# Operand rows of the attention scores at a pitch of eight, one placing DMA for both row tiles, and new order tables

**Trace summary.** The page is one execution under the profiler, slowest core; times in us unless marked ns, Lnnn a source line. Parts: engine busy times, 40 slices in busy tenths (PEclk is TensorE's granted clock), DMA queues, the critical chain, the costliest instruction groups (busy, mean ns, idle before and its releaser), DMA issues.

```text
span 514.4 us, 12569 instructions
## 1 busy us (share of the span) xinstructions
PE 467.6 (91%) x4432; PEld 312.1 (61%) x4432; DVE 390.3 (76%) x1125; ACT 355.9 (69%) x909; POOL 188.4 (37%) x362
## 2 busy tenths in 40 slices
PE   5446999998999998999999999998999999999994
PEld 2324556754445655657687556666764666797784
DVE  3638988699799899975799899865887678547354
ACT  2212857776666878789677688995686779877953
POOL 7850000261102183253132242533223547734633
PEclk9567999999999999999999999999999999999998
DMA  6163210013210021120000100020000000000001
GB/s 163 46 218 99 79 45 4 26 51 86 68 29 8 15 64 33 40 59 11 13 2 15 52 24 3 7 60 19 4 13 12 1 2 3 0 2 1 11 2 31
DMA packets 27202, 18.21 MB, mean 35 GB/s; under 512 B 8333, under 2 KB 26885, under 8 KB 27013
## 3 DMA queue, kind: packets, MB, share of 16 engines
q1 hardware_dynamic: 22101, 13.14, 9.5%
q10 hardware_dynamic: 5040, 4.27, 2.7%
HBM read 5.58 MB, written 1.05 MB: 13 GB/s over the span
## 4 chain that ended last, share of the span: by engine, by line
PE 61%; DVE 16%; ACT 8%; issue 4%; SPq 3%; POOL 3%; DMA 2%; ACTq 2%; POOLq 0%; DVEq 0%
PE psum L1030 9%; PE psum L1372 5%; PE psum L1349 5%; PE psum L1083 5%; PE psum L1142 4%; PE psum L1110 4%; ACT EX L1526 3%; PE psum L1389 3%; PE psum L1132 3%; PE psum L1285 3%; PE psum L1129 3%; DVE nmax L1778 3%; DVE nmax L1783 2%; DVE Y_rest L1939 2%; PE psum L1400 2%
## 5 line engine op out<-in xcount | busy, mean ns | idle before, releaser
L1526 ACT ACTIVATE EX<-psum 128x1024 f32<-128x1024 f32 (+1 forms) x128 | 117.8, 976 | 8.4 <-PE psum L1116 4.9
L1783 DVE TENSOR_REDUCE nmax<-psum 128x2 f32<-128x768 f32 (+1 forms) x96 | 77.5, 861 | 12.3 <-PE psum L1089 12.0
L1778 DVE TENSOR_REDUCE nmax<-psum 128x4 f32<-128x616 f32 (+1 forms) x80 | 67.6, 876 | 9.9 <-PE psum L1083 9.6
L1083 PE MATMUL psum<-K,Q 48*128 48x154 bf16 (+4 forms) x512 | 52.7, 275 | 11.4 <-DMA K<-parts 6.8
L993 POOL TENSOR_TENSOR GP<-REST,xrs 128x512 f32<-128x512 f32 (+1 forms) x48 | 32.7, 704 | 41.1 <-DVE xrs L2012 24.2
L1110 PE MATMUL psum<-Q,K 51*128 51x512 bf16 (+3 forms) x320 | 44.0, 316 | 4.0 <-DMA Q<-mrows 1.5
L1427 ACT COPY pvraw<-psum 128x512 f32<-128x512 f32 x32 | 18.6, 583 | 34.9 <-PE psum L1142 24.9
L1609 ACT ACTIVATE REST<-psum,nxmax 128x154 f32<-128x154 f32 x96 | 36.2, 393 | 9.1 <-DVE nxmax L2007 8.3
L928 POOL TENSOR_SCALAR rstd_rest<-moments_rest 128x2 f32<-128x2 f32 x32 | 8.0, 249 | 88.6 <-DVE moments_rest L1826 88.1
L1083 PEld LDWEIGHTS psum<-K,Q 48*128 48x128 bf16 x512 | 21.0, 95 | 30.7 <-issue 20.5
L1142 PE MATMUL psum<-EX,V 128*32 128x256 f32 (+3 forms) x512 | 37.8, 435 | 0.0
(11 more groups left out here) (333 smaller groups left out, 1184.5 us busy)
## 6 DMA issues: line engine op xcount, KB each, us to landing
Q<-xparts SPq DMA_DIRECT2D x48, 64.0 KB
Q<-parts SPq DMA_DIRECT2D x42, 64.0 KB
K<-parts SPq DMA_DIRECT2D x42, 64.0 KB
X<-in_x SPq DMA_DIRECT2D x4, 256.0 KB, 3.0
Q<-in_L_xattn_Wkv ACTq DMA_DIRECT2D x1, 1024.0 KB, 5.8
Q<-mrows SPq DMA_DIRECT2D x64, 6.0 KB
K<-xkparts SPq DMA_DIRECT2D x48, 19.2 KB
out<-XB_rest SPq DMA_DIRECT2D x6, 128.0 KB, 1.8
```

The lines of the kernel that those rows point to most:

```text
L1083: last = mm(to[:, r, at:at + n], Q6[a][p, b % 2, 2 * g + jj, P * q:P * q + P], K6[a][p, b % 2, 2 * g + jj, 0:n], start=True, stop=bool(a))
L1526: drains(nc.scalar.activation(dst, src, ACT.Exp), key)
L1778: last = vec.tensor_reduce(nmax[:, :, :, q], src[:, :, 0:2 * n].rearrange("p r (j k) -> p r j k", j=2), AX.X, ALU.max, negate=True)
L1783: last = vec.tensor_reduce(nmax[:, :, jj, q], src[:, :, at:at + P * (q + 1)], AX.X, ALU.max, negate=True)
```

**Old kernel.**

| what | value |
|---|---|
| time, median of 3 runs | 515.88 us (514.33 to 516.07) |
| the profiled execution's own time | 516.09 us |
| its span | 514.4 us |
| mean granted TensorE clock | 0.97 |
| PE busy | 467.6 us (91%) |
| DVE busy | 390.3 us (76%) |
| ACT busy | 355.9 us (69%) |
| POOL busy | 188.4 us (37%) |
| chain that ended last | PE 61%, DVE 16%, ACT 8%, issue 4%, SPq 3%, POOL 3%, DMA 2%, ACTq 2% |

**Reference program.**

```python
def _L0_attn_ref(x, W_qkv, q_scale, k_scale, W_out):
    q, k, v = jnp.split(jnp.einsum('bsd,de->bse', x, W_qkv), 3, axis=-1)
    q, k = _layernorm(q, q_scale), _layernorm(k, k_scale)
    # q, k, v reshaped to (B, S, 16, 8)
    scores = jnp.einsum('bshd,bthd->bhst', q / jnp.sqrt(Hd), k)
    attn = jax.nn.softmax(jnp.where(future, finfo.min, scores), axis=-1)
    return jnp.einsum('bhst,bthd->bshd', attn, v).reshape(B, S, D) @ W_out

def _L0_xattn_ref(q, k, v, ...):      # k = v = ctx_1024, 154 rows
    # qh, kh, vh: 16 heads of 8 features
    attn = softmax(qh kh^T / sqrt(8)); return (attn vh) @ Wo + bo

x = _layernorm(x + _L0_attn_ref(x, ...))
x = _layernorm(x + _L0_xattn_ref(x, ctx_1024, ctx_1024, ...))
x = _layernorm(x + _L0_ffn_ref(x, ...))     # 8 gated experts
x = _layernorm(x + _L1_attn_ref(x, ...))    # linear attention
x = _layernorm(x + _L1_xattn_ref(x, ctx_1024, ...))
x = _layernorm(x + _L1_ffn_ref(x, ...))
```

**Change tried.** A feature's six slots now lie at a pitch of eight partitions, over all 128 partitions, so that one DMA places a slot for both halves; the scores contract all 64 rows of a half. The maxima of a turn go into rows 6, 30, 54 and so on of `Q6` by one DMA instead of two. These rows and the seventh rows have to be zero when the scores are made: `Q6` is cleared by memsets on GpSimd ahead of its first use, and by one DMA for each later batch and side. The shares of the placing DMAs are dealt out anew, the load of the second batch's x is issued earlier, and `MERGE` and `BANK_OF` are new. Left out below: the rest of the two tables, and the places where a pair of semaphores becomes one and its counts follow.

```diff
@@ -35,11 +35,16 @@
 Q_PARTS = [0, 0, 0, 1, 1, 2]
 K_PARTS = [0, 1, 2, 0, 1, 0]
 SLOTS = len(Q_PARTS)
-SPLIT_ROWS = SLOTS * HD
-MAX_ROW = SPLIT_ROWS
-ST_ROWS = MAX_ROW + 3
+ROW_STEP = 8
 TILE = P // 2
 R = range(2)
+MAX_ROWS = slice(SLOTS, P, 3 * ROW_STEP)
+
+
+def shares(w, y):
+
+    parts_ = (Q_PARTS, K_PARTS)[w]
+    return [(s, parts_[s]) for s in sorted(range(SLOTS), key=lambda s: parts_[s])[y::2]]
 DVE_BLOCKS, ACT_BLOCKS = (0, 1), (2, 3)
@@ -327,31 +332,31 @@
 MERGE = (
-    "rrrrrwwrrrlrrlluurrrrrlsssssssssssrrrluuttttstlluussspptststtpuussltvssppttssuutttps"
...
+    "rrrrrrrrrlrlwwrrurrrrllsssssuuuvssssssrrtttttsssupsptsttsttpuulllssslspptststtpwuuss"
...
 )
 BANK_OF = (
-    "024613570246134602460246023456406240162406240624501624065206423602456042560246023456"
...
+    "024613570246124602456740246023460462043620462064230164206420642301642306420624067246"
...
 )
@@ -447,12 +452,20 @@
             t = TURN[b, a, g]
             return TURNS[t - 2] if t >= 2 else None
-        def placement(b, a, r, w, s, part):
+        def placement(b, a, w, s, part):
             n = C if a and w else S
-            to = (Q6, K6)[w][a][TILE * r + s:TILE * r + SPLIT_ROWS:SLOTS, b % 2, :, 0:n]
-            parts_ = (xkparts if w else xparts)[:, part, 0:n] if a else parts[:, w, part, :]
-            return to, parts_[TILE * r:TILE * r + TILE, :]
+            to = (Q6, K6)[w][a][s:P:ROW_STEP, b % 2, :, 0:n]
+            return to, (xkparts if w else xparts)[:, part, 0:n] if a else parts[:, w, part, :]
+
+        def clearing(b, a):
+
+            zeros = VXR[CR:32, :, :].rearrange("p g c -> p (g c)").bitcast(BF16)
+            return (Q6[a][MAX_ROWS, b % 2, :, :].rearrange("p (o j) t -> p o (j t)", o=4),
+                    zeros.rearrange("p (o n) -> p o n", o=1).to_broadcast([6, 4, 2 * S]))
+
+        def placed_until(b):
+            return 16 * (2 * SLOTS * (b + 1) + max(0, b - 1))
         def parity(b, a, g):
             return TURN[b, a, g] % 2
@@ -714,6 +726,7 @@
             load_x(0)
             sp.dma_start(wqkv, L0_attn_W_qkv).then_inc(qkv_loaded, 16)
+            load_x(1)
             for name, vec in (("q_scale", L0_attn_q_scale), ("k_scale", L0_attn_k_scale)):
                 for y in range(2):
                     sp.dma_start(col(name)[64 * y:64 * y + 64, :], head_column(
@@ -740,47 +753,42 @@
             assert len(early) == N_EARLY
             for dst, src in early:
                 sp.dma_start(dst, src, allow_slow_non_contiguous=True).then_inc(early_loaded, 16)
-            def place_self(b, r, w):
-
-                if b == 0 and r:
+            def place_self(b, y, w):
+
+                if b == 0 and y:
                     return
                 if b < 2:
-                    sp.wait_ge((zeros_ready, late_zeros_ready)[b], 1)
-                else:
+                    sp.wait_ge((zeros_ready, late_zeros_ready)[b], 1 if b else 1 + w)
+                elif y == w == 0:
                     filled(sp, (b - 2, "ST", 0, NQ - 1, T_UNITS[0] - 1))
-                for part in range(3):
+                    sp.dma_start(*clearing(b, 0)).then_inc(qk_placed, 16)
+                for s, part in shares(w, y):
                     sp.wait_ge(part_ready[0][part], 2 * b + 1 + w)
-                    for s, slot_part in enumerate((Q_PARTS, K_PARTS)[w]):
-                        if slot_part == part:
-                            sp.dma_start(*placement(b, 0, r, w, s, part)).then_inc(qk_placed[r], 16)
-
-            def place_cross(b, r, w):
+                    sp.dma_start(*placement(b, 0, w, s, part)).then_inc(qk_placed, 16)
+
+            def place_cross(b, y, w):
                 if b == 0:
                     sp.wait_ge(late_zeros_ready, 1)
-                    filled(sp, (0, "wM", SETUP_PRODUCTS - 1))
-                elif b >= 2:
+                    sp.wait_ge(cross_rows_ready, 1)
+                elif b >= 2 and y == 0 and w:
                     filled(sp, (b - 2, "ST", 1, NQ - 1, T_UNITS[1] - 1))
-                for part in range(3):
+                    sp.dma_start(*clearing(b, 1)).then_inc(cross_placed, 16)
+                for s, part in shares(w, y):
                     sp.wait_ge(part_ready[1][part], 2 * b + 2 - w)
-                    for s, slot_part in enumerate((Q_PARTS, K_PARTS)[w]):
-                        if slot_part == part:
-                            sp.dma_start(*placement(b, 1, r, w, s, part)).then_inc(cross_placed[r], 16)
+                    sp.dma_start(*placement(b, 1, w, s, part)).then_inc(cross_placed, 16)
             def mT(b, a, g):
                 if b or g:
-                    sp.wait_ge(max_placed[a], 32 * (NQ * b + g))
+                    sp.wait_ge(max_placed[a], 16 * (NQ * b + g))
                 drained(sp, (b, "mT", a, g))
-                for r in R:
-                    p = TILE * r + MAX_ROW
-                    sp.dma_start(Q6[a][p:p + 3, b % 2, 2 * g:2 * g + 2, :].rearrange(
-                        "p j t -> p (j t)"), mrows[24 * r:24 * r + 24, parity(b, a, g), :]
-                        ).then_inc(max_placed[a], 16)
+                sp.dma_start(Q6[a][MAX_ROWS, b % 2, 2 * g:2 * g + 2, :].rearrange(
+                    "p j t -> p (j t)"), mrows[:, parity(b, a, g), :]).then_inc(max_placed[a], 16)
             def out_product(b, a):
                 if a == 0 and b + 2 < B:
@@ -801,7 +809,6 @@
                         sp.dma_start(eb[E * m:E * m + E, m, :], L0_ffn_expert_b
                                      ).then_inc(eb_loaded, 16)
-            load_x(1)
             work = {"place": place_self, "xplace": place_cross, "mT": mT, "out": out_product,
                     "store": store, "wT": wT}
             for b, what, *at in steps:
@@ -859,24 +866,20 @@
             pool.wait_ge(consts_ready, 1)
             pool.wait_ge(wqkv_ready, 1)
-            for r in R:
-                nc.gpsimd.memset(words(K6[0][TILE * r + 32:TILE * r + TILE, 0, :, :]),
-                                 TWO_ONES).then_inc(zeros_ready, 1)
-                pool.wait_ge(zeros_ready, r + 1)
+            for w, value in enumerate((0.0, TWO_ONES)):
+                nc.gpsimd.memset(words((Q6, K6)[w][0][:, 0, :, :]), value).then_inc(zeros_ready, 1)
+                pool.wait_ge(zeros_ready, w + 1)
             step(nc.gpsimd.memset(cT[:, :, :], 0.0))
             nc.gpsimd.memset(eb[:, :, :], 0.0).then_inc(first_zeros_ready, 1)
             pool.wait_ge(first_zeros_ready, 1)
+            step(nc.gpsimd.memset(words(K6[1].rearrange("p b h t -> p (b h) t")), 0.0))
+            step(nc.gpsimd.memset(K6[1].rearrange("p b h t -> p (b h) t").bitcast(F32)[
+                :, :, 0:C // 2], TWO_ONES))
             def late_zeros():
-                for r in R:
-                    step(nc.gpsimd.memset(words(K6[0][TILE * r + 32:TILE * r + TILE, 1, :, :]),
-                                          TWO_ONES))
-                step(nc.gpsimd.memset(words(K6[1].rearrange("p b h t -> p (b h) t")), 0.0))
-                for r in R:
-                    step(nc.gpsimd.memset(
-                        K6[1][TILE * r + 32:TILE * r + TILE, :, :, :].rearrange(
-                            "p b h t -> p (b h) t").bitcast(F32)[:, :, 0:C // 2],
-                        TWO_ONES))
+                pool.wait_ge(qk_normed, 1)
+                for w, value in enumerate((0.0, TWO_ONES)):
+                    step(nc.gpsimd.memset(words((Q6, K6)[w][0][:, 1, :, :]), value))
                 step(nc.gpsimd.memset(VXR[:, :, :], 0.0))
                 for j in range(4):
                     step(nc.gpsimd.memset(
@@ -975,6 +978,8 @@
                     k, m = place[(b, "wM", n)]
                     pool.wait_ge(bank_filled[k], m + 1)
+                    nc.gpsimd.memset(words(Q6[1].rearrange("p b h t -> p (b h) t")), 0.0
+                                     ).then_inc(cross_rows_ready, 1)
                     nc.gpsimd.memset(XP, 0.0).then_inc(pads_ready, 1)
             def sums(b, h, u):
@@ -1071,15 +1076,14 @@
                 if a == b == u == g == 0:
                     pe.wait_ge(consts_ready, 1)
                 if u == g == 0:
-                    for r in R:
-                        pe.wait_ge((cross_placed if a else qk_placed)[r], 16 * QK_DMAS * (b + 1))
+                    pe.wait_ge(cross_placed if a else qk_placed, placed_until(b))
                 key = (b, "S", a, g, u)
                 fill(key)
                 to = pair(key)
                 for at, jj, q in PIECES[a][u]:
                     n = C if a else P * (q + 1)
                     for r in R:
-                        p = slice(TILE * r, TILE * r + SPLIT_ROWS)
+                        p = slice(TILE * r, TILE * r + TILE)
                         last = mm(to[:, r, at:at + n], Q6[a][p, b % 2, 2 * g + jj, P * q:P * q + P],
                                   K6[a][p, b % 2, 2 * g + jj, 0:n], start=True, stop=bool(a))
                     for e in (() if a else (1, 0)):
@@ -1429,17 +1433,15 @@
             def flat(t):
```

(58 more changed lines are left out.)

**After the run.** The kernel now needs 2.5% less time.

The changed kernel takes 502.65 us (median of 4 runs, 501.62 to 503.8), the kernel before 515.98 us in the same session, 13.3 us less by the medians. The ratio of the times is 0.9753 with a 95% interval of 0.9722 to 0.9785. (The ratios in this document are not the quotients of the two medians; the two differ by up to 0.2%.) The profiled execution's span fell from 514.4 to 500.2 us.

What follows compares the result with a forecast made beforehand. It took TensorE to bound the kernel from 110 to 320 us. 516 us less 2 (start), 2 (maxima) and 1 (tables) gave 511 us, between 504.5 and 516.5.

Steps and rivals of the forecast that it cites:

- I take 2 us off the start: Before the first scores: three K placements instead of six on ScalarE's queue, about 0.65 us each, save 2 us.
- I allow them 1 us: New order tables: their effect can't be derived from rows; with less issue time to plan for, 1 us saved.
- The strongest way to the other side: Between 110 and 320 us: new tables open TensorE waits of 8 us; with 4 us saved, 520 us; slower had 0.16.
- What the change does to DMA issue can hardly be seen: From 110 to 320 us: TensorE bounds the kernel, busy 98.71 and 104.53 us of two 105 us stretches; no saving counted.
- 2 us from one DMA for the maxima instead of two: A turn's maxima: issue falls from 1.59 to about 0.8 us; TensorE's weight loads lost 4.2 us in 9 waits; 2 us saved.
- 64 rows instead of 48 or 51 cost nothing: Scores' matmuls: contracting 64 rows should leave their time, taken to follow the columns.
- The clearing DMAs and memsets hide: GpSimd, idle enough, clears 4,096 words a partition more; clearing DMAs of batches 2 and 3 hide behind full TensorE work.

**Why the prediction was wrong: the start and the tables were sized far too low.**

The prediction took three savings off 516 us, 2 us at the start for fewer DMA issues, 2 us for the placed maxima and 1 us for the new order tables, and came to 511 us, between 504.5 and 516.5. The kernel took 502.65 us, 13.3 us less than before. The direction was right, the size was not. **The main cause of the outcome is two gains of about equal size. Everything but the new tables brings 6.0 us of span (ratio 0.9881), all ahead of the first exponential: GpSimd's clears no longer stop VectorE's norms, the projections behind the norms ran at a higher clock, and half as many K placements are issued ahead of the first scores. The new order tables, which pay only with half as many placing DMAs, bring the ratio from 0.9881 to 0.9753, another 6.6 us.**

- *"I take 2 us off the start."* This term failed: the first scores came 7.07 us earlier (28.91 instead of 35.98 us). What it counted, the six K placements on ScalarE's queue, it sized rightly: 3.91 us became 2.11 and the landing 2.75 became 2.42, 2.1 us together. It left out what stands ahead of them. 2.47 us came from a line of the diff that the prediction does not mention: GpSimd waits for the first norm before it clears. In the trace before, four norms of VectorE took 3.78 us while GpSimd cleared; in the changed kernel they take 1.11 us. The other 2.47 us came between the copy of the second batch's x and the end of its projections, whose copies stand ahead of the K placements in ScalarE's order; the projections took 3.33 instead of 5.45 us, at a mean granted clock of 0.95 (20 to 24 us) instead of 0.50 (24 to 28 us). What raised the clock stays open.
- The Q placements on ScalarE's queue became shorter too (4.87 to 2.57 us), and it looks as if the K placements stood behind them. The traces speak against it: in seven of the eight kernels measured, the first K issue starts 0.10 us behind the end of the last projection (in the eighth 0.65 us), and the Q issues had ended 0.7 to 4.1 us before that end. In the changed kernel without GpSimd's wait, with the Q placements halved but most of the projections at the lower clock, the way from the copy of x to the first K issue still took 6.21 us, against 6.53 us in the kernel before. At the higher clock, six Q issues would have come into play: 4.87 us from 20.38 us would end at 25.25, behind the projections at 24.28 us (an estimate from the two traces). So the shorter Q issues are a condition of the gain, not a term of it.
- The wait and the fewer DMAs each help alone, and a little more together. With the wait alone added to the kernel before, the first scores came at 32.7 us, 3.3 us earlier, and the time fell by 2.3 us (0.9956). With the wait taken out of the changed kernel, they came at 33.3 us, 2.7 us earlier than before, and 1.0% or about 5 us were lost against the changed kernel. With both they came 7.1 us earlier. The mean granted clock from 20 to 24 us was 0.95, 0.94 and 0.86 in the three kernels that had both, and 0.50 in the five others, each in the one execution traced; so a part of what they gained together is the clock.
- *"I allow them 1 us"*, for the new tables: this term failed too. They are worth 6.6 us with the new rows (0.9881 to 0.9753). In the spans it is 8.2 us: 1.9 us ahead of the first exponential, 5.8 us between the first and the last, and 0.5 us behind. Of the 5.8 us against the kernel before, 2.5 us is idle time of TensorE (348.4 less 336.6 busy, against 342.6 less 333.3), and 3.3 us is busy time; which moves of steps did it stays open.
- *The strongest way to the other side*, that the new tables open waits of TensorE and the kernel takes 520 us: this did not happen, but the mechanism is real. With the old rows and the new tables the kernel took 4.0% more, and with the new rows, the new tables and 24 placing DMAs a batch and side instead of 12 it took 3.5% more than before. In the latter the scores waited 6.4, 3.9 and 5.9 us for rows that DMAs of 0.64 us of issue each had yet to place, and the granted clock fell to 0.50 with each of the three waits. Half the issues is what makes the new order pay; the prediction treated the two as separate terms of a sum.
- *"What the change does to DMA issue can hardly be seen"* from 110 to 320 us, where TensorE is full: for the old order it held, since that kernel with the new rows is 348.4 us from first to last exponential, the same as before. For the new order it is wrong: with twice the placing DMAs the same stretch took 25.7 us more, and two of the three waits, 6.4 and 3.9 us, lie between 110 and 320 us.
- *2 us from one DMA for the maxima instead of two*: not settled. With two DMAs put back the time rose by 0.3% and the span by 0.9 us, within the overlap of the intervals. The waits for the maxima did fall, from 4.2 to 0.4 us on the weight loads of the transposed scores. The working was loose as well: nine waits at 0.5 us make 4.5 us, and no row says why 2 of them should be saved.
- *64 rows instead of 48 or 51 cost nothing*: it held. The scores' matmuls have a median of 237 ns in both kernels, the transposed ones 332 ns.
- *The clearing DMAs and memsets hide*: no wait for them is among TensorE's longest. GpSimd's later clears hide only because they wait for the norms, though; without that wait the kernel took the 1.0% more that is told above.

The rule for two transfers to halves of the partitions in the Trainium skill, "DMA: Bandwidth & Descriptors", section Rules for kernel authors, is not to split them but to use one transfer over 128 partitions. The runs agree and give the price: with every placing DMA split into halves the changed kernel took 6.1% longer, and on SyncE's queue three issues over all partitions took 1.84 us at the start where six over halves took 4.16 us in the kernel before.

**What to carry to other kernels.**

Follow an engine's DMA issues as work on its own queue, and ask what ends last ahead of them before crediting what became shorter: here the halved K issues gave 1.8 us, while the halved Q issues ahead of them ended before the projections did in both kernels and are no part of the 7.1 us. Read an order table and the latency that it was made for as one change: the new order gained 6.6 us with 12 placing DMAs a batch and side and lost far more than that with 24. A wait that a diff adds to an idle engine deserves a look at what that engine shares with a busy one.

**What the runs showed of the hardware.**

GpSimd's memsets stop VectorE's norms almost completely. One norm (128x128, f32 in and out of SBUF) took 342 ns without a clear beside it, and a median of 1,772 ns beside memsets of some 1.8 us each; ScalarE's four norms at the same time took 1.65 us in both kernels (lines of the kernel before, then of the changed one: shortest, median and longest ns):

```profile
L1730 DVE TENSOR_SCALAR qkn<-qkn,qkmoments,qkrstd x4: 1635/1772/1903, 16.1 to 18.2; 128x128 f32<-128x128 f32 x4
```

```profile
L1730 DVE TENSOR_SCALAR qkn<-qkn,qkmoments,qkrstd x4: 341/342/343, 16.3 to 17.1; 128x128 f32<-128x128 f32 x4
```

The Trainium skill, "SBUF — State Buffer", section Who interferes with whom, says that such a VectorE instruction can take both ports, that it then contends with GpSimd for a shared pair, and that the loser is blocked for the whole instruction. The trace agrees: a norm takes about as long as a clear. Not every VectorE instruction is held: a SCALAR_TENSOR_TENSOR took 0.75 us beside a clear of 1.80 us in the changed kernel (at 19.33 us), and 0.75 us beside only short ones in the kernel before (at 24.48 us).

A placing DMA's time on the issuing queue went by the number of DMAs, not by their size: six placements of 64 KB took 3.97 us and three of 128 KB 1.85 us of SyncE's queue in the second batch, and six of 19.2 KB took 3.97 us too.

The granted clock at the start differs between kernels whose TensorE did much the same. From 20 to 24 us it was mostly at the 2.4 GHz level in the changed kernel and at the 1.2 GHz level with the placing split, after 2.54 and 2.80 us of work in the 4 us before (stretch, length, busy us, clock, DMA share, GB/s):

```profile
16.00:20.00 4.00, 2.54 (x12) 0.50 0.00 0
20.00:24.00 4.00, 3.33 (x12) 0.95 0.66 184
```

```profile
16.00:20.00 4.00, 2.80 (x12) 0.50 0.02 0
20.00:24.00 4.00, 3.33 (x8) 0.50 0.44 116
```

Four of the projections took 1.56 us at the one and 2.93 us at the other; no run here shows why the clock rose in only one of these two.
